# A first norm and a last norm on VectorE, and GpSimd's norms in two passes over 512 columns

### What does this kernel compute?

```python
def _layernorm(x, axis=-1, eps=1e-05):
    m = jnp.mean(x, axis=axis, keepdims=True)
    v = jnp.var(x, axis=axis, keepdims=True)
    return (x - m) / jnp.sqrt(v + eps)

def _L0_gnn_ref(x, adj_matrix, gamma1, beta1, gamma2, beta2, W1, b1, W2, b2):
    ...
    normed = layer_norm(x, gamma1, beta1)
    qkv = normed.reshape(b_, n_, H, HD).transpose(0, 2, 1, 3)
    ...
    scores = jnp.einsum('bhqd,bhkd->bhqk', qkv, qkv) * scale
    ...
x = _layernorm(x + _L0_gnn_ref(x, adj, ...), axis=-1)
x = _layernorm(x + _L1_gnn_ref(x, adj, ...), axis=-1)
x = _layernorm(x + _L2_gnn_ref(x, adj, ...), axis=-1)
x = _layernorm(x + _L3_gnn_ref(x, adj, ...), axis=-1)
```

### What does the change do?

`scale_here`, four instructions of 128 columns with two scalars each, becomes two passes over all 512 columns: subtract the mean, then multiply by the root, each with a broadcast operand. `round_off`, `q_affine` and `q_part` take the engine as an argument. For the first batch VectorE does the norm ln1, the affine step and the three parts, right behind its statistics; for the last batch VectorE does the norm ln_out. GpSimd still makes all roots, and does the other 15 batches of both norms. The three functions that move are the same but for the engine's name, so their old text is cut here.

```diff
@@ -303,7 +303,7 @@
         class Norm:
 
 
-            def __init__(self, name, roots=4):
+            def __init__(self, name, roots=4, passes=NT):
                 self.st, self.mv = sb(name + "_st", [P, NT, 6]), sb(name + "_mv", [P, NT, 2])
                 self.ve, self.rs = sb(name + "_ve", [P, NT]), sb(name + "_rs", [P, NT])
                 self.shift = None
@@ -311,7 +311,7 @@
                     self.minus, self.shift = sb(name + "_minus", [P, NT]), sb(name + "_shift", [P, NT])
                 self.stat = steps(name + "_stat", 2 * NT)
                 self.root = steps(name + "_root", roots)
-                self.done = steps(name + "_done", NT)
+                self.passes, self.done = passes, steps(name + "_done", passes)
 
             def stats(self, dve, b, src):
                 if b:
@@ -344,12 +344,16 @@
 
             def scale_here(self, pool, b, src, dst):
                 pool.wait_ge(self.root.sem, self.root.upto(b, 2))
-                for t in range(NT):
-                    pool.tensor_scalar(dst[:, t, :], src[:, t, :], self.mv[:, t, 0:1], self.rs[:, t:t + 1],
-                                       ALU.subtract, ALU.mult).then_inc(self.done.sem, 1)
+                over_row = [P, NT, D]
+                pool.tensor_tensor(dst[:, :, :], src[:, :, :], self.mv[:, :, 0:1].broadcast_to(over_row),
+                                   ALU.subtract).then_inc(self.done.sem, 1)
+                pool.wait_ge(self.done.sem, self.done.upto(b, 1))
+                pool.tensor_tensor(dst[:, :, :], dst[:, :, :], self.rs[:, :].rearrange("p (t a) -> p t a", a=1).broadcast_to(over_row),
+                                   ALU.mult).then_inc(self.done.sem, 1)
 
         ln2, lnf, ln_x2, ln_x3 = (Norm(name) for name in ("ln2", "lnf", "ln_x2", "ln_x3"))
-        ln1, ln_out, ln_g = (Norm(name, roots=2) for name in ("ln1", "ln_out", "ln_g"))
+        ln1, ln_out = (Norm(name, roots=2, passes=2) for name in ("ln1", "ln_out"))
+        ln_g = Norm("ln_g", roots=2)
 
         ctx.enter_context(nc.allow_non_contiguous_dma(reason="columns of a few hundred constants, once"))
         block = ctx.enter_context(nc.Block())
@@ -401,6 +405,34 @@
 
         def ring(use, b):
             return T[T_RANK[use, b] % RING_T]
+
+        def round_off(eng, v, b, k, part, left, src):
+            eng.wait_ge(v.sem, v.upto(b, k - 1))
+            eng.tensor_copy(part, src).then_inc(v.sem, 1)
+            eng.wait_ge(v.sem, v.upto(b, k))
+            eng.tensor_tensor(left, src, part, ALU.subtract).then_inc(v.sem, 1)
+
+        def q_affine(eng, b):
+            eng.wait_ge(s_qload, 16 * 2)
+            eng.wait_ge(ln1.done.sem, ln1.done.upto(b, 2))
+            eng.tensor_tensor(qn[:, :, :], qn[:, :, :], rows_of(g1b), ALU.mult).then_inc(q_v.sem, 1)
+            eng.wait_ge(q_v.sem, q_v.upto(b, 1))
+            if b >= 3:
+                eng.wait_ge(s_value, valued("A", H0 - 1, b - 3))
+            eng.tensor_tensor(VA[b % 3][:, :, :, 0:D0], heads(qn[:, :, :]), heads(rows_of(be1b)),
+                               ALU.add).then_inc(q_v.sem, 1)
+
+        def q_part(eng, b, k):
+            part = QP[:, :, k, :]
+            if k == 0:
+                if b:
+                    eng.wait_ge(s_qturn, 16 * NT * b)
+                round_off(eng, q_v, b, 3, heads(part), heads(qn[:, :, :]), VA[b % 3][:, :, :, 0:D0])
+            if k == 1:
+                round_off(eng, q_v, b, 5, part, qn[:, :, :], qn[:, :, :])
+            if k == 2:
+                eng.wait_ge(q_v.sem, q_v.upto(b, 6))
+                eng.tensor_copy(part, qn[:, :, :]).then_inc(q_v.sem, 1)
 
         @block.sync
         def _(sp):
@@ -480,7 +512,7 @@
                 sp.dma_start(tiles(saved, b), x2[:, :, :]).then_inc(s_saved, 16)
 
             def store(b):
-                sp.wait_ge(ln_out.done.sem, ln_out.done.upto(b, NT))
+                sp.wait_ge(ln_out.done.sem, ln_out.done.upto(b, 2))
                 sp.dma_start(tiles(out, b), xo[:, :, :]).then_inc(s_out, 16)
 
             def row(v):
@@ -559,34 +591,6 @@
-            def round_off(v, b, k, part, left, src):
...
-            def q_affine(b):
...
-            def q_part(b, k):
...
@@ -631,7 +635,7 @@
                 pool.tensor_copy(lpart["h"][:, :], lsd[:, :]).then_inc(lp_v.sem, 1)
                 pool.wait_ge(lp_v.sem, lp_v.upto(b, 1))
                 pool.tensor_tensor(lsd[:, :], lsd[:, :], lpart["h"][:, :], ALU.subtract).then_inc(lp_v.sem, 1)
-                round_off(lp_v, b, 3, lpart["m"][:, :], lsd[:, :], lsd[:, :])
+                round_off(pool, lp_v, b, 3, lpart["m"][:, :], lsd[:, :], lsd[:, :])
                 pool.wait_ge(lp_v.sem, lp_v.upto(b, 4))
                 pool.tensor_copy(lpart["l"][:, :], lsd[:, :]).then_inc(lp_v.sem, 1)
 
@@ -653,9 +657,10 @@
                     ln_x3.roots(pool, b)
                 if (b := on(at, WHEN_POOL["out_roots"])) is not None:
                     ln_out.roots(pool, b)
-                    if b:
-                        pool.wait_ge(s_out, 16 * b)
-                    ln_out.scale_here(pool, b, OC, xo)
+                    if b < B - 1:
+                        if b:
+                            pool.wait_ge(s_out, 16 * b)
+                        ln_out.scale_here(pool, b, OC, xo)
                 if (b := on(at, WHEN_POOL["add_up"])) is not None:
                     add_up(b)
                 if (b := on(at, WHEN_POOL["x1_bias"])) is not None:
@@ -666,12 +671,12 @@
                     ln1.roots(pool, b)
                     if b:
                         pool.wait_ge(q_v.sem, q_v.upto(b, 0))
-                    ln1.scale_here(pool, b, xin[b % 3], qn)
-                if (b := on(at, WHEN_POOL["q_affine"])) is not None:
-                    q_affine(b)
+                        ln1.scale_here(pool, b, xin[b % 3], qn)
+                if b := on(at, WHEN_POOL["q_affine"]):
+                    q_affine(pool, b)
                 for k in range(3):
-                    if (b := on(at, WHEN_POOL[f"q_part{k}"])) is not None:
-                        q_part(b, k)
+                    if b := on(at, WHEN_POOL[f"q_part{k}"]):
+                        q_part(pool, b, k)
 
             def general_pool(b):
                 for k in range(2):
@@ -926,7 +931,7 @@
                 before = OC_RANK["CD"[k], b]
                 if before:
                     norm = ln_x3 if OC_TURN[before - 1][0] == "C" else ln_out
-                    dve.wait_ge(norm.done.sem, norm.done.upto(OC_TURN[before - 1][1], NT))
+                    dve.wait_ge(norm.done.sem, norm.done.upto(OC_TURN[before - 1][1], norm.passes))
                 dve.wait_ge(oc_r[k].sem, oc_r[k].upto(b, 1))
                 for t in range(NT):
                     ins = dve.scalar_tensor_tensor(out=OC[:, t, :], in0=OR[:, D * t:D * (t + 1)], scalar=rdC[:, k, t:t + 1],
@@ -953,6 +958,9 @@
                 if (b := on(at, WHEN_DVE["attend3"])) is not None:
                     attend(1, x3, b)
                     ln_out.stats(dve, b, OC)
+                    if b == B - 1:
+                        dve.wait_ge(s_out, 16 * b)
+                        ln_out.scale_here(dve, b, OC, xo)
                 for k in range(GROUPS):
                     if (b := on(at, WHEN_DVE[f"group_a{k}"])) is not None:
                         group_a(b, k)
@@ -968,6 +976,11 @@
                 if (b := on(at, WHEN_DVE["ln1_stats"])) is not None:
                     dve.wait_ge(s_xin, 16 * (b + 1))
                     ln1.stats(dve, b, xin[b % 3])
+                    if b == 0:
+                        ln1.scale_here(dve, b, xin[b % 3], qn)
+                        q_affine(dve, b)
+                        for k in range(3):
+                            q_part(dve, b, k)
                 if at == FOLD:
                     fold_constants()
                 for (kind, k), b, i in due(at, SCORES):
```

More of the change, by code:

```diff
@@ L560, in _ @@
             pool.wait_ge(s_const, 6)
-            def round_off(v, b, k, part, left, src):
[L563 to L566, removed]
-            def q_affine(b):
[L569 to L576, removed]
-            def q_part(b, k):
-                part = QP[:, :, k, :]
-                if k == 0:
-                    if b:
[L582 to L588, removed]
             def split(b, g):
```

### Where does the old version spend its time?

One profiled execution on the slowest core, in us unless ns is written; L12 is line 12 of the kernel. 1 busy time (PEld: TensorE's weight loads), 2 busy tenths in 40 slices (PEclk: granted clock), 3 DMA queues, 4 the chain that ended last, 5 costly groups with the idle time before them and its releaser, 6 DMA issues. The chain is left out here.

```text
span 1348.8 us, 27408 instructions
## 1 busy us (share of the span) xinstructions
PE 1232.8 (91%) x8884; PEld 734.8 (54%) x8974; DVE 1039.0 (77%) x2977; ACT 1049.3 (78%) x2257; POOL 634.9 (47%) x858
## 2 busy tenths in 40 slices
PE   0687999999999999999999999999999999998864
PEld 0123355666565565666565665656665655656543
DVE  5555879888888978888888978898888888575832
ACT  1145698979797988979797989979797979887842
POOL 4235263646554564645564554736465325242221
PEclk9988999999999999999999999999999999989986
DMA  4756252415352332605253523525152511010000
GB/s 100 136 93 133 69 103 56 97 29 107 69 107 69 87 77 65 111 23 99 67 107 69 106 61 81 90 60 109 21 107 68 99 27 41 10 48 2 17 17 9
DMA packets 145745, 95.83 MB, mean 71 GB/s; under 512 B 72128, under 2 KB 129088, under 8 KB 145600
## 3 DMA queue, kind: packets, MB, share of 16 engines
q1 hardware_dynamic: 145600, 94.03, 33.2%
HBM read 63.84 MB, written 14.68 MB: 58 GB/s over the span
## 5 line engine op out<-in xcount | busy, mean ns | idle before, releaser
L856 DVE CUSTOM_DVE_ANT_0 spill<-S,bias 128x512 bf16<-128x512 f32 x512 | 335.2, 685 | 105.1 <-PE S L1066 104.2
L721 ACT ACTIVATE PT<-T 128x512 f32<-128x512 f32 x512 | 281.1, 597 | 107.9 <-PE T L1094 56.0
L866 DVE CUSTOM_DVE_ANT_0 Y<-S,bias 128x512 f32<-128x512 f32 x384 | 254.5, 686 | 86.0 <-PE S L1066 68.8
L701 ACT ACTIVATE Y<-Y 128x512 f32<-128x512 f32 x384 | 275.1, 723 | 12.6 <-DVE Y L874 12.4
L723 ACT ACTIVATE PT<-T 128x512 f32<-128x512 f32 x384 | 207.2, 596 | 49.6 <-PE T L1105 47.7
L1066 PE MATMUL S<-stR,stL 96*128 96x512 bf16 x512 | 189.5, 399 | 52.4 <-DMA stR<-query_parts 50.8
L874 DVE SCALAR_TENSOR_TENSOR Y<-Y 128x2052 f32<-128x2052 f32 x96 | 222.4, 2316 | 2.4
L1105 PE MATMUL T<-identf,Y 128*128 128x128 f32 x1536 | 207.1, 279 | 11.7 <-ACT Y L701 7.4
L1105 PEld LDWEIGHTS T<-identf,Y 128*128 128x128 f32 x1536 | 177.7, 143 | 58.9 <-issue 30.4
L1093 PE MATMUL T<-stR,stL 99*128 99x512 bf16 x512 | 197.1, 385 | 8.7 <-issue 5.0
L1094 PE MATMUL T<-mask,identh 128*128 128x512 bf16 x422 | 162.0, 384 | 0.0
(11 more groups left out here) (130 smaller groups left out, 1894.3 us busy)
## 6 DMA issues: line engine op xcount, KB each, us to landing
adji<-in_adj SPq DMA_DIRECT2D x16, 1024.0 KB, 5.8
adjj<-in_adj SPq DMA_DIRECT2D x16, 1024.0 KB, 6.1
stL<-query_parts SPq DMA_DIRECT2D x96, 128.0 KB, 4.7
stR<-query_parts SPq DMA_DIRECT2D x96, 128.0 KB, 6.9
query_parts<-qT SPq DMA_DIRECT2D x16, 384.0 KB, 3.1
xin<-in_x SPq DMA_DIRECT2D x16, 256.0 KB, 3.5
layer_result<-x SPq DMA_DIRECT2D x16, 256.0 KB, 6.1
out<-xo SPq DMA_DIRECT2D x16, 256.0 KB, 6.4
```

Source lines behind the costliest of these rows:

```text
L701: act.activation(y, y, ACT.Exp, bias=Y[n % 2][:, i, N:N + 1], scale=-1.0, accum_out=total).then_inc(s_exp, 1)
L721: act.activation(dst, src, ACT.Exp, scale=D0 ** -0.5).then_inc(s_weighed, 1)
L856: dve.tensor_tensor_reduce(out=spill[:, n % NT, :], in0=src, in1=bias0[b % 2][:, i, :], scale=1.0, scalar=-3e38, op0=ALU.add, op1=ALU.max, ...
L866: dve.tensor_tensor_reduce(out=Y[r % 2][:, i, 0:N], in0=src, in1=bias1[b % 2][:, rows, :], scale=-1.0, scalar=3e38, op0=ALU.add, op1=ALU.m ...
```

### How fast was the old version?

| what | value |
|---|---|
| three runs | 1348.32, 1348.55, 1350.47 us, median 1348.55 us |
| the profiled execution's own time | 1350.57 us |
| its span in the profile | 1348.8 us |
| PE (TensorE matmul) busy | 1232.8 us, 91% of the span |
| PEld (TensorE weight load) busy | 734.8 us, 54% |
| ACT (ScalarE) busy | 1049.3 us, 78% |
| DVE (VectorE) busy | 1039.0 us, 77% |
| POOL (GpSimd) busy | 634.9 us, 47% |
| granted TensorE clock, mean | 0.978 of full speed |

### Did it help?

The edit hardly moved the run time (-0.38%).

| what | before | after |
|---|---|---|
| eight runs of each, median | 1349.51 us | 1344.43 us |
| lowest and highest | 1347.76 to 1353.03 us | 1342.40 to 1347.68 us |
| the profiled execution's span | 1348.8 us | 1342.6 us |
| POOL busy in that span | 634.9 us | 596.2 us |

The ratio of after to before is 0.9962, with a 95% interval of 0.9947 to 0.9977: about 5.1 us less, between 3.1 and 7.2. The forecast was 7.0 us less.

What follows compares the result with a forecast made beforehand. PE is busy for 91% of the span in a fixed order, so time comes off before its first matmul and behind its last: 1348.55 - 5.0 - 1.6 - 0.4 = 1341.5 us, between 1338 and 1345.5.

Steps and rivals of the forecast that it cites:

- Ahead of the first matmul: Before PE's first matmul: first batch's norm and parts on VectorE end at 12.5 instead of 17.63 us, minus 5.0 us.
- Behind the last matmul: Ahead of the last store: two VectorE passes, 1.5 us, replace four GpSimd norm steps, 3.13 us; minus 1.6 us.
- Between: Other batches: GpSimd's norms get shorter, but VectorE waited only 3.6 us for OC and PE hides the parts; minus 0.4 us.
- the rival: The 30 norms on GpSimd: 512-column passes hold up VectorE 0.47 us each, 14 us, giving 1356 us; slower had chance 0.04.

### Why was the prediction right, but for the end of the program?

**The main cause.** The first batch's norm and parts on VectorE bring PE's first matmul forward from 40.81 to 35.27 us. With that alone the kernel took 0.9966 of the time before (0.9954 to 0.9979), 4.6 us less, and with the whole change 0.9962 (0.9947 to 0.9977), 5.1 us less. In six profiled kernels the first matmul came at 34.7 to 36.0 us in the three with this part of the change, and at 40.4 to 41.8 us in the three without. The other two parts do not show in the time: with only GpSimd's passes the kernel took 1.0002 of the time before (0.9991 to 1.0013), with only the last norm on VectorE 0.9994 (0.9980 to 1.0008).

**Ahead of the first matmul: right.** The forecast took 6.2 us for nine instructions on VectorE, from one 128x512 step of 0.69 us, with the rest of the chain moving as it stands: minus 5.0. The nine took 5.8 us, 6.41 to 12.20 (a step 0.69, a cast 0.43), and the rest of the chain, transposes, the copy in DRAM and stacks, is 23.07 us after and 23.18 before: minus 5.54 in this pair of executions. That VectorE's bias and memsets could be late without harm held as well.

**Behind the last matmul: wrong.** For the last norm the forecast subtracted the four GpSimd steps (3.13 us) and added two VectorE passes (1.5 us), and let the store's gain of 1.6 us be the end's gain. The store did leave 1.78 us earlier, counted from the last result. But the step asked only what the store waits for, and not what else VectorE still had to do: the flag that all engines load before they leave stood right behind the norm in VectorE's order. Before, that work ran beside GpSimd's norm, and VectorE drained (the last step of an engine before all leave the program together) at 1345.0 us, 3.5 us ahead of SyncE. After, the flag came at 1337.74 us, and VectorE drained at 1342.3, 1.7 us behind SyncE. From the last result to the end it was 11.03 us before and 10.99 after. With the last norm alone on VectorE it was 11.06 us. With the whole change, but the flag made ahead of the norm, SyncE was last again and the stretch 9.93 us: that undoes the cause and leaves the change. It gave back 1.06 us and not all of the 1.6, as the last store took 0.9 us longer to land in that execution, and VectorE drained only 0.7 us ahead of SyncE.

Most of VectorE's way out is one gap, behind the branch over the part of the program that runs only when the flag is raised. In the kernel after (queue, operation, count: duration ns, start us):

```profile
L369 ACTq COMPARE_BRANCH  x1: 45/45/45, 1338.6 to 1338.6; - x1
L369 DVEq COMPARE_BRANCH  x1: 72/72/72, 1339.0 to 1339.0; - x1
```

VectorE's drain follows at 1342.3, 3.2 us behind the branch, while ScalarE's follows at 1339.1, 0.5 us behind its own. In the kernel before, VectorE's gap was 3.1 us (branch 1341.8, drain 1345.0). The Trainium skill ("Runtime: NRT & Kernel Launch", Instruction fetch mechanics) says that a taken branch to a page outside the fetched window waits for a fetch by DMA. VectorE's gap would fit that, but no run here took the fetch away, so what fills the gap is not shown.

**Between: too small a term to be seen, and the rival half right.** For the stretch from the first matmul to the last result the forecast counted 0.4 us, since PE hides the work. It took them from 3.6 us that VectorE was idle ahead of the steps that write OC. That idle time is 3.6 us after as well, so no gain was made there; its row names nothing that VectorE waited for, so that it was a wait for OC was not read from it. The forecast named GpSimd's wide passes holding up VectorE as the strongest way to a slower kernel, for which it gave 0.04. They do hold it up: VectorE's 96 steps over 2052 columns took 2383 ns in the mean instead of 2316. One such meeting in the kernel after, from the timelines (start us, duration us) of VectorE and then of GpSimd:

```profile
992.00 2.94 DVE L879 SCALAR_TENSOR_TENSOR Y<-Y 128x2052 f32<-128x2052 f32 x1
```

```profile
991.75 1.04 POOL L348 TENSOR_TENSOR qn<-xin,ln_mv 128x512 f32<-128x512 f32 x1
992.87 2.97 POOL L351 TENSOR_TENSOR qn<-qn,ln_rs 128x512 f32<-128x512 f32 x1
```

GpSimd's first pass runs from 991.75 to 992.79; VectorE's step starts in it and takes 2.94 us instead of 2.29, 0.65 more, and GpSimd's second pass, 1.04 us when undisturbed, lasts until VectorE's is done, at 994.94, and 0.90 us longer. The Trainium skill ("SBUF — State Buffer", SBUF: two separate sides) says that a VectorE operation with two SBUF inputs and a GpSimd operation that reads SBUF hold a shared port pair in turn, each for its whole instruction. The trace agrees to within 0.14 us: each of the two steps ends that much earlier than if it had begun only at the other's end (992.79 and 2.29 us, 994.94 and 1.04 us). The forecast's rival priced this at 14 us on the path. With GpSimd's passes alone it was 6.8 us of VectorE's time and nothing that shows in the kernel's, 1.0002 of the time before. In that kernel PE is busy for 199.3 to 200.0 of each 200 us between 241 and 1041 us, while VectorE has 27 to 29 us to spare in each. The 0.6 us by which the stretch differs in the profiled executions before and after is less than three kernels differ by whose work there is that of before: 1295.2, 1297.0 and 1298.9 us.

**The sum.** Forecast 1341.5 us from a median of 1348.55, measured 1344.43 against 1349.51 in eight runs each. The end's 1.6 us that did not come are close to the 1.9 us between the 7.0 forecast and the 5.1 measured, but the interval of the measurement, 3.1 to 7.2 us less, holds both numbers: it is the traces that show the step at the end wrong, and not the time. That the total came close owes something to luck, as the first step alone, 5.0 us off 1348.55, is 1343.6 us, well inside the 1338 to 1345.5 us that were forecast, whatever the end does.

### What carries over to other kernels?

When a step moves to another engine, read what that engine does behind it, up to its last instruction: a step taken off one chain lengthens another, and at the end of this program two chains were 3.5 us apart before the change and 1.7 us after it, in the other order. Where one engine is busy without a break, as PE was here, expect little of a change to the others, and look at the two ends, in which the engines wait for each other. A stall that shows in the rows need not cost time: the 6.8 us here did not, on an engine that was idle for 27 to 29 of each 200 us. Idle time in sum is a hint and no proof; the run with that part alone is the proof.

### What did the hardware show that was not expected?

- On GpSimd one step over 128 columns with two scalars took 0.79 us (median) and one pass over 512 columns 1.04 us where undisturbed, so that two wide passes (2.1 us) beat four narrow steps (3.1 us). In the mean neither has these times, since some of either kind take far longer, up to 2.9 us a narrow step and 3.0 a wide pass: for the first norm four narrow steps took 4.4 us before (1108 ns each) and two wide passes 3.6 after (1045 and 2586 ns), for the last norm 4.8 (1202 ns each) and 2.2 (1044 and 1170 ns).
- GpSimd's busy time fell by less than its norms gained. With only the passes changed, the norms' rows lost some 53 us, and a cast of 128x16, 0.2 us by itself, gained 25: it now starts beside VectorE's longest step in 26 of 32 cases instead of 14, and takes 2.2 us there.
- VectorE's leaving of the program took 3.2 us after its branch, ScalarE's 0.5 us.
- From the first matmul to the last result the six profiled executions took 1294.7 to 1298.9 us. The two longest had a mean granted clock of 0.977, the two shortest 0.980 and 0.981. The clock does not explain every difference: with only the first batch moved, two executions with the same 0.981 took 1341.95 and 1348.18 us. A spread of 4.2 us is 0.3% of this kernel, more than the passes or the last norm could bring.
